# Row tiles for the score products of a first attention and for the 0/1 products of routing weights

### What does this kernel compute?

```python
attn = jnp.einsum('bqhd,bkhd->bhqk', q, k) * scale          # 16 heads of 8
attn = jnp.where(causal, attn, -jnp.inf)
attn = jax.nn.softmax(attn, axis=-1)
out = jnp.einsum('bhqk,bkhd->bqhd', attn, v).reshape(B, T, C)
...
comb = jnp.zeros((T, E), x.dtype).at[jnp.arange(T)[:, None], topk_i].add(topk_w)   # E = 64
h = jax.nn.silu(jnp.einsum('th,eih->eti', x, eg_w)) * jnp.einsum('th,eih->eti', x, eu_w)
routed = jnp.einsum('eti,ehi,te->th', h, ed_w, comb)
return (shared + routed).reshape(B, S, H)
```

### Which lines change?

The queries stay in one tile `q_rows` of 4 x 32 rows; the zero-padded `q_stack`, its clearing on GpSimd and the 16 copies into it go away. S and ST contract over the 32 rows of their head, on both operands. The units are re-cut so that one unit has the pieces of one head, ordered so that heads alternate (`tiled_order` plans with four row tiles, a switch between tiled and whole-array products, and a weight load); the last step's exponentials of a block become four of 256 columns in place of two of 512. In the expert layers the routing weights are laid out by quarters of 16 experts (two halves each, 32 rows); four 0/1 products, one for each quarter, stand together and write four banks, experts taken in an order that visits the quarters in turn; gate keeps one bank, up has one in the first layer and two in the second. The 0/1 matrix that is loaded is a quarter in columns, written to four row groups.

```diff
-            q_stack = lb("q_stack", [P, NG, HG, T], F16)
+            q_rows = lb("q_rows", [P, NG, T], F16)
...
-            for g in range(NG):
-
-                sp.wait_ge(stacked, (g + 1) * chunks)
-                for h in range(HG):
-                    rows = slice(PITCH1 * h, PITCH1 * (h + 1))
-                    sp.dma_start(q_stack[rows, g, h, :], q_flat[rows, g, :]).then_inc(placed, 16)
-            sp.wait_ge(placed, 16 * NG * HG)
...
     def units(self, half):
-        units = []
-        for h in range(HG):
-            if half:
-                units += [[(h, i, 0, BANK, 0, False)] for i in range(self.HALF)]
-            for some in ([3], [0, 2]):
...
-            if h % 2:
-                units.append([(h - 1, 1, half * BANK, 2 * P, 0, True), (h, 1, half * BANK, 2 * P, 2 * P, True)])
-        return units
+        lists = []
+        if half:
+            lists += [[(i, 0, BANK, 0, False)] for i in range(self.HALF)]
+        for some in ([3], [0, 2], [1]):
...
+            lists.append(pieces)
+        return [[(h,) + piece for piece in pieces] for pieces in lists for h in range(HG)]
...
-                         [[(h + x, first + 2, 2 * P, BANK, 2 * P * x) for x in range(2)] for h in h4[::2]]]
+                         [[(h, first + 2, 2 * P, BANK, 0)] for h in h4]]
...
-                        last = nc.tensor.matmul(at[:, col:col + width], q_stack[:, g, h, t * P:(t + 1) * P],
-                                                k_stack[:, g, k0:k0 + width], start=True, stop=True)
+                        last = nc.tensor.matmul(at[:, col:col + width], q_rows[head(h), g, t * P:(t + 1) * P],
+                                                k_stack[head(h), g, k0:k0 + width], start=True, stop=True)
...
-                        last = nc.tensor.matmul(dst[:, col:col + q1 - q0], k_stack[:, g, j * P:(j + 1) * P],
-                                                q_stack[:, g, h, half * BANK + q0:half * BANK + q1], start=True, stop=True)
+                        last = nc.tensor.matmul(dst[:, col:col + q1 - q0], k_stack[head(h), g, j * P:(j + 1) * P],
+                                                q_rows[head(h), g, half * BANK + q0:half * BANK + q1], start=True, stop=True)
...
-    ACC, GATE, UP, WEIGHT = 0, 2, 4, 6
+    ACC, GATE, UP, WEIGHT = 0, chunks, chunks + 1, QUARTERS
+    UPS = WEIGHT - UP
...
-    order = [PAIRS] + list(range(PAIRS))
+    AQ = PAIRS // QUARTERS
+    order = [PAIRS] + [q * AQ + a for a in range(AQ) for q in range(QUARTERS)]
...
-            def pick(u):
-                p, k = units[u]
-                bank_free("P", u)
-
-                pe.wait_ge(comb_ready, k + 1)
-                nc.tensor.matmul(turn_bank("P", u)[:, 0:width], w["pick"][:, p, :], comb[:, chunk(k)], start=True, stop=True)\
-                    .then_inc(weight_ps, 1)
+            def pick_four(n):
+                first = groups[n]
+                k = units[first][1]
+                if n:
+                    pe.wait_ge(hidden_done, groups[n - 1] + QUARTERS)
+                pe.wait_ge(comb_ready, k + 1)
+                for u in range(first, first + QUARTERS):
+                    q, a = divmod(units[u][0], AQ)
+                    rows = slice(q * QROWS, (q + 1) * QROWS)
+                    last = nc.tensor.matmul(weight_bank(u), w["pick"][rows, a, :], comb[rows, chunk(k)], start=True,
+                                            stop=True)
+                last.then_inc(weight_ps, 1)
...
-                if u >= 2:
-
-                    pe.wait_ge(silu_done, u - 1)
-                product(bank(GATE + u % 2)[:, 0:width], p, 0, xh[:, chunk(k)], xl[:, chunk(k)], True, True)\
+                if u:
+
+                    pe.wait_ge(silu_done, u)
+                product(bank(GATE)[:, 0:width], p, 0, xh[:, chunk(k)], xl[:, chunk(k)], True, True)\
                     .then_inc(gate_ps, 1)
-                if u >= 2:
-
-                    pe.wait_ge(gated_done, u - 1)
-                product(bank(UP + u % 2)[:, 0:width], p, 1, xh[:, chunk(k)], xl[:, chunk(k)], True, True)\
+                if u >= UPS:
+
+                    pe.wait_ge(gated_done, u - UPS + 1)
+                product(bank(UP + u % UPS)[:, 0:width], p, 1, xh[:, chunk(k)], xl[:, chunk(k)], True, True)\
                     .then_inc(up_ps, 1)
...
-                if u - 1 in picks:
-                    pick(u - 1)
...
                 if u >= LAG:
                     down(u - LAG)
+                if u in groups and (begun or u > groups[0]):
+                    pick_four(groups.index(u))
```

More of the change, by code:

```diff
@@ L51 @@
 PICKED = PAIRS
+QUARTERS, QROWS, QE = 4, P // 4, E // 4
 WU2 = STACKS2 * P + C
@@ L128, in kernel_program @@
         xh, xl = x_halves[:, 0, :], x_halves[:, 1, :]
-        begun = keep("first_weight_halves", [P, KT // 2, 2, E], F16)
+        begun = keep("first_weight_halves", [P, KT // 2, QUARTERS, 2, QE], F16)
         with ExitStack() as layer:
@@ L233, in norm_phase @@
         if start:
-            x_in, q_stack, ident_loaded, first_loaded, first, later_loaded, later = start
+            x_in, v_group, ident_loaded, first_loaded, first, later_loaded, later = start
             @block.sync
@@ L242, in _ @@
                     sp.dma_start(dst.ap(), src).then_inc(first_loaded if n else ident_loaded, 16)
-                for dst, src in later:
+                for dst, src in later[:-1]:
                     sp.dma_start(dst.ap(), src).then_inc(later_loaded, 16)
+                dst, src = later[-1]
+                for r in range(0, P, QE):
+                    sp.dma_start(dst[r:r + QE, :, :], src).then_inc(later_loaded, 16)
         @block.vector
@@ L298, in _ @@
         def _(pool):
[L299 to L303, removed]
             if start:
-                clear_some(0, 5)
+                nc.gpsimd.memset(v_group[:, :, :, :, D:D + 1], 1.0)
+                nc.gpsimd.memset(v_group[:, :, :, :, D + 1:], 0.0)
             pool.wait_ge(preset, 1)
@@ L391, in clear, with project_first @@
     return nc.gpsimd.memset(stack[:, :, :, :].rearrange("p s h t -> p (s h t)").bitcast(U32), 0)
-def project_first(nc, ph, w, xnT, v_group, q_flat, q_stack, k_stack, bank, first):
+def project_first(nc, ph, w, xnT, v_group, q_rows, k_stack, bank, first):
     chunks = T // BANK
@@ L740, in take, with tiled_order, bank_free, into_tile @@
                                          bias=self.w["factors"][:, CK2:CK2 + 1])
-HOP = 0.2
-def mixed_order(todo, steps, s_banks, st_banks, probs, first_units, transfer, lead, chain, after, ahead):
+HOP, SWITCH, LOAD = 0.2, 0.12, 0.1
+def tiled_order(todo, steps, s_banks, st_banks, probs, first_units, transfer, chain, after, ahead):
     free, exps, values, whole = [], [], [], []
     maxima, rows, sums = {}, {}, {}
-    keys_done = pe = dve = act = pool = 0.0
-    turn = turned_back = n = i = given = 0
+    pe = dve = act = pool = 0.0
+    tiles, tiled = [0.0] * HG, True
+    left = [[unit for unit in todo if unit[0][1] == b] for b in range(1 + max(step[0] for step in steps))]
+    turn = turned_back = n = i = 0
     stage, chain_at = 0, None
-    blocks = 1 + max(step[0] for step in steps)
     order = []
-    while True:
[L761 to L766, removed]
+    def bank_free():
+        at = len(free)
+        if at < first_units:
+            return free[at - s_banks - st_banks] + HOP if at >= s_banks + st_banks else 0.0
+        return max(free[first_units - 1], free[at - s_banks]) + HOP
+    def into_tile(h):
+        return max(pe if tiled else pe + SWITCH, tiles[h] + LOAD if tiles[h] > pe - LOAD else 0.0)
+    def whole_array():
+        return max([pe] + [t + SWITCH for t in tiles]) if tiled else pe
+    while True:
+        given = sum(len(units) for units in left)
+        if chain_at is None and given <= ahead and turned_back > after:
             chain_at = dve
@@ L780, in mixed_order @@
         if chain_at is not None and stage < len(chain):
-            at = max(pe, chain_at, bank_free() + HOP if chain[stage][0] == "PE" else 0.0)
-            choices.append((at, -0.5, chain[stage][1]))
+            at = max(whole_array(), chain_at, bank_free() if chain[stage][0] == "PE" else 0.0)
+            choices.append((at, -0.5, chain[stage][1], None))
         if turn in maxima:
[L784 to L788, removed]
+            choices.append((max(whole_array(), bank_free(), maxima[turn] + HOP), -1.0, ("MT", turn, 0, 0), None))
+        b = next((b for b, units in enumerate(left) if units), None)
+        if b is not None:
+            for unit in left[b][:HG]:
+                start = max(into_tile(unit[1]), bank_free())
+                choices.append((start, dve - start + 0.01 * left[b].index(unit), unit[0], unit))
         if n < len(steps) and n - probs < len(values) and steps[n][0] in rows:
-            start = max(pe, exps[-st_banks] + HOP if len(exps) >= st_banks else 0.0, rows[steps[n][0]])
-            choices.append((start, act - start, ("ST", n, i, 0)))
```

(131 more changed lines are left out.)

67 lines of the change are left out of this document (25 added, 42 removed).

### Where does the old version spend its time?

One profiled execution on the slowest core, in us unless ns is written; L12 is line 12 of the kernel. 1 busy time (PEld: TensorE's weight loads), 2 busy tenths in 40 slices (PEclk: granted clock), 3 DMA queues, 4 the chain that ended last, 5 costly groups with the idle time before them and its releaser, 6 DMA issues. The chain is left out here.

```text
span 501.7 us, 8038 instructions; the slowest of 8 cores (499.0 to 501.7 us)
## 1 busy us (share of the span) xinstructions
PE 424.6 (85%) x2617; PEld 205.1 (41%) x2617; DVE 349.9 (70%) x964; ACT 306.4 (61%) x562; POOL 187.0 (37%) x218
## 2 busy tenths in 40 slices
PE   2966998999997799999999999845658878957996
PEld 1322443233333244444444444313315444524884
DVE  2699899898977577698557865457678876026664
ACT  4856985498986665754555755425336776943663
POOL 7114366032631236455555555433301011101554
PEclk9976999799999999999999999958567999985998
DMA  5344221202100081000000000000100000000000
GB/s 125 112 109 102 69 80 33 63 21 75 49 1 1 1 216 43 2 0 0 1 1 3 0 1 0 1 1 1 42 0 1 2 1 1 2 0 2 1 3 11
DMA packets 11594, 14.80 MB, mean 30 GB/s; under 512 B 2432, under 2 KB 10112, under 8 KB 11232
## 3 DMA queue, kind: packets, MB, share of 16 engines
q1 hardware_dynamic: 11552, 14.29, 10.8%
HBM read 12.53 MB, written 0.13 MB: 25 GB/s over the span
## 5 line engine op out<-in xcount | busy, mean ns | idle before, releaser
L2219 POOL TENSOR_TENSOR hl_moe<-hidden_moe,hh_moe 128x512 f16<-128x512 f32 (+1 forms) x99 | 98.9, 999 | 94.4 <-ACT hh_moe L1999 93.4
L1999 ACT ACTIVATE hh_moe<-hidden_moe 128x512 f16<-128x512 f32 (+1 forms) x99 | 55.3, 559 | 75.9 <-DVE hidden_moe L2162 74.0
L2162 DVE TENSOR_TENSOR hidden_moe<-ps,gated_moe 128x512 f32<-128x512 f32 (+1 forms) x96 | 57.8, 602 | 52.0 <-DVE gated_moe L2154 39.9
L1167 ACT ACTIVATE prob_attention<-ps 128x512 f32<-128x512 f32 x144 | 75.1, 605 | 24.0 <-PE ps L1115 23.7
L1090 PE MATMUL ps<-k_stack,q_stack 128*128 128x512 f16 (+1 forms) x192 | 56.2, 365 | 9.1 <-DVE half_max_attention L1260 4.4
L1260 DVE CUSTOM_DVE_ANT_0 junk_attention<-ps,w_causal 128x512 bf16<-128x512 f32 (+3 forms) x128 | 54.9, 483 | 5.2 <-PE ps L1090 4.8
L2154 DVE SCALAR_TENSOR_TENSOR gated_moe<-ps,act_g_moe 128x512 f32<-128x512 f32 (+1 forms) x96 | 56.9, 593 | 1.6 <-ACT act_g_moe L2021 1.1
L2021 ACT ACTIVATE act_g_moe<-ps 128x512 f32<-128x512 f32 (+1 forms) x99 | 50.5, 511 | 4.1 <-PE ps L1670 4.0
L1115 PE MATMUL ps<-q_stack,k_stack 128*128 128x512 f16 (+2 forms) x192 | 51.1, 343 | 1.3 <-ACT prob_attention L1167 1.0
L1668 PE MATMUL ps<-x_halves,wh 128*128 128x512 f16 x132 | 50.0, 379 | 0.0
L1669 PE MATMUL ps<-x_halves,wl 128*128 128x512 f16 x132 | 50.0, 379 | 0.0
(11 more groups left out here) (253 smaller groups left out, 715.7 us busy)
## 6 DMA issues: line engine op xcount, KB each, us to landing
raw_weights_attention<-in_experts SPq DMA_DIRECT2D x33, 192.0 KB, 2.8
w_pick<-in_pick SPq DMA_DIRECT2D x1, 1024.0 KB, 12.9
q_stack<-q_flat SPq DMA_DIRECT2D x16, 64.0 KB, 2.0
w_k_decay<-in_k_decay SPq DMA_DIRECT2D x1, 960.0 KB, 11.4
w_b_wu<-in_b_wu SPq DMA_DIRECT2D x1, 864.0 KB, 7.9
x_tok<-in_x SPq DMA_DIRECT2D x2, 256.0 KB, 3.9
q_stack<-max_neg_attention SPq DMA_DIRECT2D x32, 1.0 KB
w_b_wq<-in_b_wq SPq DMA_DIRECT2D x1, 512.0 KB, 5.5
```

The lines of the kernel that those rows point to most:

```text
L1167: nc.scalar.activation(prob[:, n % PROBS, i, 0:width], bank(S_BANKS + t % ST_BANKS)[:, 0:width], ACT.Exp, scale=scale).then_inc(exp_done, 1)
L1999: nc.scalar.activation(hh[:, u % RING, :], hidden[:, u % RING, :], ACT.Copy).then_inc(high_done, 1)
L2162: nc.vector.tensor_tensor(hidden[:, u % RING, :], turn_bank("P", u)[:, 0:width], gated[:, u % RING, :], ALU.mult)\
L2219: nc.gpsimd.tensor_tensor(hl[:, u % RING, :], hidden[:, u % RING, :], hh[:, u % RING, :], ALU.subtract)\
```

### How fast was the old version?

| | |
|---|---|
| median time | 503.33 us |
| the profiled execution | 503.46 us, span of its slowest core 501.7 us |
| busy, share of the span: TensorE / VectorE / ScalarE / GpSimd | 85% / 70% / 61% / 37% |
| granted TensorE clock, mean over the span | 0.915 |
| first attention | about 34 to 175 us |
| first expert layer | about 175 to 322 us |
| second expert layer | about 454 us to the end |
| S products (line 1090) / ST products (line 1115) | 56.2 us / 51.1 us busy, 192 each |
| 0/1 products (line 1929) | 33.4 us busy, 96 |

### Did it help?

The edit cost 5.8% of the run time.

The changed kernel takes 533.09 us (median of 4 runs, 531.26 to 533.42); the kernel before takes 503.33. The ratio is 1.058, with a 95% interval from 1.053 to 1.063: slower by almost 6%. In some runs some or all cores show a lower granted clock and the time is longer, as in two of the four of the kernel before made beside this result (530 us), in all sixteen of it made beside the experiments (529 to 541 us) and in two of five of one experiment (515 and 544 us); these are left out, and experiments are set against the undisturbed 503.3 us.

A forecast was written before the change was run, and what follows sets the result against it. VectorE was to become first attention's bound. From 503.3 us, less 8 (first attention), 7 (first expert layer) and 2 (second), plus 1 (stalls), came about 487 us; forecast 486, between 472 and 498 in 8 cases of 10.

The forecast's parts named there:

- The step that failed: First attention: TensorE's load falls as score products of different heads overlap, VectorE becomes the bound; some 8 us gained.
- those 8 us: First attention: VectorE's idle time ahead of maxima, 4.2 and 2.6 us in the two largest groups, some 8 with smaller ones.
- The rival that the prediction priced: Attention: 32-row products leave TensorE at its lower clock, some 90 us stretched by a third of PV and transposes; 515 us; slower 0.07.
- the 8 us expected from the expert layers: Both expert layers: 7 us from the first and 2 from the second, less 1 us of stalls.
- Four routing products: First expert layer: as four row tiles they take an estimated 0.4 us of the array in place of 0.87.
- The first expert layer was to give 7 us: First expert layer: cheaper routing products save 0.45 us for each of 16 groups, 7 us.
- stalls in its single gate and up banks: Gate and up products lose their second bank: stalls only where routing steps crowd VectorE, costing 1 us.
- The second layer was to give 2 us: Second expert layer: half the columns and 8 groups, TensorE 34.78 of 38 us busy, so 2 us gained.
- the prediction's own sum of 487.3: Whole kernel: 503.3 - 8 - 7 - 2 + 1, written as about 487 us, with 486 us given as the figure.

### Why was the prediction wrong?

The prediction said 486 us, from 472 to 498, with 0.74 for faster; measured were 533.1. Main cause: with score products (S, for VectorE's maxima, and ST, for ScalarE's exponentials) over 32 rows of the array, TensorE's granted clock in first attention fell from 0.93 to 0.58 on the slowest core, that is, most of the stage ran at 1.2 GHz and not at 2.4. The stage went from 139.9 to 175.8 us. With nothing changed but the rows of a product, the kernel took 503.1 us over 128 rows, 504.8 over 64 and 533.2 over 32; and the same last block of the changed kernel took 17.02 us on a core at full clock and 23.61 on one at 0.57.

Point by point:

- The step that failed: the prediction said that TensorE's load falls in first attention, that VectorE so becomes the bound, and that some 8 us of VectorE's idle time ahead of its maxima come back. The load was counted in array time at the old clock. At the lower clock all of TensorE's work in the stage grew, the PV products from 605 to 1000 ns each though nobody had touched them, and VectorE's idle time ahead of the largest group of maxima grew from 4.2 to 13.0 us.
- Even at full clock those 8 us were not there. With the attention's new plan (one unit per head, heads in turn), six of its eight blocks ran at a clock of 1.00 both over 128 rows and, on four of the eight cores, over 64 rows: on one core of each they take 81.5 and 80.5 us together, so overlap in two tiles gave 1 us there. Over 32 rows only the last block ran at full clock, on one core: 17.0 us, as against 17.0 over 64 rows and 17.1 over 128. VectorE has no maxima left in that block; ScalarE is busy for 12.5 of the 17.0 us, mostly with exponentials, and the ST products there wait for it. The Trainium skill says, on the page "TensorEngine Tiling (Array Packing)", section "PSUM Bottleneck", that faster tiled products can leave the emptying of PSUM as the bound; this block's three equal times agree.
- The rival that the prediction priced, the lower clock through the attention, is what happened. It was given a chance of 0.07 and 515 us, and both were too small. With the 8 us expected from the expert layers, 515 us allows first attention some 20 us more than before; it took 36 more. The price stretched only PV and transposes; the score products were at the lower clock too, and the two other engines waited for them.
- The evidence for that rival was on the table. Between 44 and 54 us of the kernel before, TensorE was drawn 9.83 us busy of 10 at a clock of 0.63. A full busy column did not mean a full clock there, and with an added 128-row product ahead of each S product the engine was even drawn 64.18 us busy of 65.40 at 0.50. Over 128, 64 and 32 rows it was drawn busy for 89, 86 and 88% of first attention, at clocks of 0.95, 0.86 and 0.58: the drawn busy time does not tell them apart. The Trainium skill, "TensorE: Matmul & The Clock Gate", section "What's actually happening", has the gate follow how busy TensorE has been of late. Making each 32-row S product twice agrees with that, as the clock rose from 0.58 to 0.72; the profile's busy time is not a measure to read it from.
- Not foreseen: the new plan by itself. With whole-array products it takes 503.1 us against 498.3 with the old plan. The first block is 4.5 us longer, the seven others together 0.9 shorter, and 1.1 us lie behind the attention. Why that block is longer was not tried.
- Four routing products were to take 0.4 us in place of 0.87: right, a group takes 0.42. The first expert layer was to give 7 us, less 1 for stalls in its single gate and up banks: the stalls were mis-sized, 4.8 us for 1. From the attention's last tile to the layer's last addition it went from 152.4 to 150.0 us, 2.4 us gained, since TensorE now waits for Silu and for the gated tile in those banks. The profile after puts 2.9 and 1.9 us of TensorE's waits there, the longest 1.6 and 1.2 us each, where the profile before has none. The second layer was to give 2 us: right, 2.1 us from the copy of its turned routing weights to its last addition.
- With the expert layers alone the kernel took 498.3 us, so 5.0 us of the 8 expected were there, and the attention's part took 35 away. Of the 6.5 us that the changed kernel won behind first attention, some 2 lie in the second attention, which the change leaves alone; with the expert layers alone it was 0.5 there, and the cause is open. The figure of 486 us is also 1 us under the prediction's own sum of 487.3, without a reason given.

The waits of TensorE in the first expert layer of the changed kernel (us in total, times, longest):

```profile
PE ps L1663 <- ACT act_g_moe L2010: 2.9, 2, 1.6
PE ps L1663 <- DVE gated_moe L2143: 1.9, 2, 1.2
PE ps L1663 <- POOL hl_moe L2208: 1.3, 2, 0.8
```

### What carries over to other kernels?

Before products are packed into row tiles, look whether TensorE bounds the stage by more than the other engines would: where it was nearly level with VectorE and ScalarE, as in this first attention, overlap gave little, and a clock at half speed slowed everything else that TensorE did in the stage. Price such a change twice, at the clock of before and at half of it, and read the granted clock beside the busy share. Where tiles are wanted all the same, try the wider ones: here two tiles of 64 rows kept the clock at 0.86 and the time within 2 us of whole-array products (504.8 against 503.1), though they saved no time either; four of 32 took 533.2.

### What did the runs show of the hardware that was not expected?

- Cores with the same program and the same amount of work went different ways in one execution: first attention of the changed kernel took 157.7 us at a clock of 0.71 on core 3 and 175.8 us at 0.58 on core 2. With the same plan over 128 rows all eight cores lay between 142.4 and 143.4 us. What decides it for a core was not found.
- Adding 192 products did not make the kernel slower: 527.5 and 529.9 us with each S product made twice, against 531.3 to 533.4, with first attention on the slowest core down from 175.8 to 170.0 us and its clock up from 0.58 to 0.72. What the clock goes by, beyond that it rose with the rows of a product and with the number of 32-row products, these runs leave open.
- Alternating products over 32 and over 128 rows, each pair into the same bank, start 0.32 us apart at full clock, products of one kind 0.215 us. The weight load starts 0.31 us after the product before in the one case, together with it in the other.
